# A vision block with a selective scan on eight cores: Softplus for both groups' steps, and a new order of work

### What is the reference?

```python
h = tok_ref(x, ...)                                  # patches @ conv_w + bias + position
h = concatenate([cls_tok for each image, h], axis=1)
h = h + attn_ref(layernorm(h), ...)
h = h + ffn_ref(layernorm(h), ...)

# attn_ref
xz = x @ W_in; x_inner, z = split(xz, 2)
x_conv = silu(conv1d(x_inner, conv_w, K=4) + conv_b)
Bm, Cm = split(x_conv @ W_x, 2)
delta = softplus(x_conv @ W_dt + b_dt)
A = -exp(A_log)
def step(h, inp):
    x_t, d_t, B_t, C_t = inp
    h = exp(d_t[:, :, None] * A) * h + (d_t * x_t)[:, :, None] * B_t[:, None, :]
    return h, einsum('bds,bs->bd', h, C_t)
y = (scan(step) + D * x_conv) * silu(z)
out = layernorm(y @ W_out) * gamma + beta

# ffn_ref: bitlinear quantises x per token to 8 bits and w to -1, 0, 1
up, gate = split(bitlinear(x, w_in, g_in), 2)
y = bitlinear(silu(gate) * up, w_out, g_out)
```

### What does the change do?

Group 1's steps are made by ScalarE's Softplus out of PSUM, as group 0's are; clamp, Exp, Ln and maximum are no longer called. The C rows of tile 0 are written to DRAM and loaded back ahead of the write of the embeddings. States of block (0, 1) are now summed in pairs and those of (2, 2) no longer are. VectorE weighs units 4 and 8 too. Group 1's product of step and input goes from VectorE to GpSimd, the copies of the turned inputs and of one turned B from ScalarE to VectorE. The order lists and the PSUM banks are new, some products of group 1 stand in other places, and the filler products (`warm`) ahead of the tail's products have other counts. The diff, with parts of the TensorE list left out:

```diff
--- before.py
+++ after.py
@@ -94,7 +94,7 @@
 
 
 SPLIT_SUMS = {(2, 2): ((0, 1), (2,))}
-PAIRED = {(0, 0), (0, 2), (0, 3), (1, 1), (2, 0), (2, 2)}
+PAIRED = {(0, 0), (0, 1), (0, 2), (0, 3), (1, 1), (2, 0)}
 PE_MADE = {(1, 2), (2, 1), (2, 2), (1, 0), (1, 1), (2, 0)}
 TURNED = sorted({t for t, _ in PE_MADE})
 C_SELECTED = {(0, 0)}
@@ -103,8 +103,8 @@
 HALVED = {NT - 1}
 D_BY_PE = {0}
 ZEROED = [t for t in range(NT) if t not in D_BY_PE]
-DVE_WEIGHED = {10, 13, 25, 27}
-SOFTPLUS = {0}
+DVE_WEIGHED = {4, 8, 10, 13, 25, 27}
+SOFTPLUS = {0, 1}
 
 
 def sum_parts(t, i):
@@ -130,104 +130,101 @@
 
 SP_ORDER = ['in0', 'in1', 'x10', 'x11', 'wi', 'tap1', 'tap2', 'tap0', 'tap3', 'dtx', 'raw1', 'raw2', 'wo', 'rows']
...
-    9: [("conv", 1, 0, 2), ("conv", 1, 1, 2), ("conv", 1, 2, 2), ("conv", 1, 3, 2), ("conv", 1, 4, 2),
-        ("conv", 1, 5, 2), ("conv", 1, 6, 2), ("conv", 1, 7, 2), ("conv", 1, 8, 2), ("conv", 1, 9, 2),
-        ("conv", 1, 10, 2), ("w", 9, 0, 1)],
-    10: [("w", 10, 0, 4)],
-    11: [("conv", 1, 11, 2), ("z", 0, 0, 5), ("z", 1, 0, 0), ("dt", 1, 0, 3), ("selB", 0, 3, 5), ("bT", 1, 0, 0),
-        ("bT", 2, 0, 2), ("dterm", 0, 0, 7), ("bc", 1, 0, 6), ("w", 11, 0, 0)],
-    12: [("sum", 0, 0, 7), ("sum", 1, 0, 7), ("turnu", 1, 0, 3), ("turnu", 2, 0, 1), ("sum", 2, 0, 7), ("w", 12, 0, 3)],
...
+    1: [("selC", 0, 0, 1), ("z", 0, 0, 6), ("selB", 0, 1, 7), ("w", 1, 0, 3)],
+    2: [("conv", 1, 0, 4), ("w", 2, 0, 1)],
+    3: [("selB", 0, 2, 5), ("w", 3, 0, 0)],
+    4: [("w", 4, 0, 3)],
+    5: [("conv", 1, 1, 4), ("w", 5, 0, 1)],
+    6: [("w", 6, 0, 0)],
+    7: [("w", 7, 0, 7)],
+    8: [("conv", 1, 2, 4), ("conv", 1, 3, 4), ("conv", 1, 4, 4), ("conv", 1, 5, 4), ("conv", 1, 6, 4),
+        ("conv", 1, 7, 4), ("conv", 1, 8, 4), ("conv", 1, 9, 4), ("conv", 1, 10, 4), ("conv", 1, 11, 4),
+        ("z", 1, 0, 2), ("dt", 1, 0, 4), ("bc", 1, 0, 5), ("bT", 1, 0, 1), ("selB", 0, 3, 4), ("w", 8, 0, 0)],
+    9: [("w", 9, 0, 3)],
+    10: [("w", 10, 0, 6)],
+    11: [("dterm", 0, 0, 7), ("sum", 0, 0, 7), ("turnu", 1, 0, 1), ("turnu", 2, 0, 5), ("sum", 1, 0, 7),
+        ("bT", 2, 0, 1), ("sum", 2, 0, 7), ("w", 11, 0, 2)],
+    12: [("w", 12, 0, 3)],
...
-    len(UNITS): [("sum", 7, 0, 7), ("out", 1, 0, 1), ("turn1", 0, 0, 0), ("sum", 8, 0, 7), ("sum", 9, 0, 7),
-        ("sum", 10, 0, 7), ("gate", 0, 0, 2), ("up", 0, 0, 5), ("out", 2, 0, 3), ("warm", 6, 0, 7),
-        ("turn1", 1, 0, 4), ("warm", 2, 0, 7), ("gate", 1, 0, 0), ("warm", 2, 0, 7), ("up", 1, 0, 1),
...
+    len(UNITS): [("dterm", 2, 0, 7), ("out", 1, 0, 1), ("turn1", 0, 0, 2), ("sum", 7, 0, 7), ("sum", 8, 0, 7),
+        ("sum", 9, 0, 7), ("sum", 10, 0, 7), ("gate", 0, 0, 4), ("up", 0, 0, 2), ("out", 2, 0, 6), ("warm", 4, 0, 7),
+        ("turn1", 1, 0, 3), ("warm", 4, 0, 7), ("up", 1, 0, 3), ("gate", 1, 0, 0), ("warm", 6, 0, 7),
...
 DVE_BEFORE = {
     0: [("first_moments", 0), ("normalise", 0), ("first_moments", 1), ("normalise", 1), ("first_moments", 2),
-        ("normalise", 2), ("make_u", 0, 1), ("make_eye", 0), ("split_bc", 0), ("x_inner", 1, 0), ("make_w", 0),
-        ("make_w", 1)],
-    1: [("keep_c", 0, 0)],
-    2: [("make_w", 2)],
+        ("normalise", 2), ("make_eye", 0), ("make_u", 0, 1), ("split_bc", 0), ("x_inner", 1, 0), ("make_w", 0),
+        ("keep_c", 0, 0)],
+    1: [("make_w", 1), ("make_w", 2)],
     3: [("make_w", 3), ("make_w", 4)],
     5: [("make_w", 5)],
-    6: [("make_w", 6), ("make_w", 7)],
+    6: [("weigh_state", 4), ("make_w", 6), ("make_w", 7)],
     8: [("make_w", 8)],
-    9: [("clamp_delta", 1, 0), ("make_w", 9), ("keep_b", 1), ("make_w", 10), ("make_w", 11), ("make_delta", 1, 0),
-        ("split_bc", 1), ("make_u", 1, 0)],
-    12: [("weigh_state", 10)],
-    15: [("scan_out", 0), ("weigh_state", 13)],
-    16: [("d_term", 1)],
-    17: [("out_moments", 0)],
+    9: [("weigh_state", 8), ("split_bc", 1), ("make_w", 9), ("keep_b", 1), ("make_w", 10), ("make_w", 11)],
+    10: [("keep_uT", 1)],
+    12: [("keep_uT", 2), ("weigh_state", 10)],
+    13: [("keep_b", 2)],
+    14: [("scan_out", 0), ("weigh_state", 13)],
+    16: [("out_moments", 0)],
+    17: [("d_term", 1)],
     18: [("out_normal", 0)],
-    25: [("weight_scales", 0), ("scan_out", 1), ("first_scales", 0)],
-    29: [("weigh_state", 25)],
-    len(UNITS): [("out_moments", 1), ("weigh_state", 27), ("out_normal", 1), ("scan_out", 2), ("first_scales", 1),
-        ("first_eps", 0), ("ffn_gate", 0), ("out_moments", 2), ("quantise_first", 1), ("out_normal", 2),
-        ("first_scales", 2), ("quantise_first", 2), ("first_eps", 1), ("ffn_gate", 1), ("ffn_amax", 0),
-        ("second_scales", 0), ("first_eps", 2), ("ffn_gate", 2), ("ffn_amax", 1), ("second_scales", 1),
-        ("second_rest", 0), ("ffn_amax", 2), ("second_scales", 2), ("final", 0), ("quantise_second", 2, 1),
-        ("second_rest", 2), ("keep_second", 2, 1), ("final", 1), ("final", 2)],
+    26: [("weight_scales", 0), ("weigh_state", 25), ("scan_out", 1), ("first_scales", 0)],
+    len(UNITS): [("weigh_state", 27), ("out_moments", 1), ("first_rest", 0), ("out_normal", 1), ("scan_out", 2),
+        ("first_scales", 1), ("first_rest", 1), ("quantise_first", 1), ("ffn_gate", 0), ("out_moments", 2),
+        ("first_eps", 0), ("out_normal", 2), ("first_scales", 2), ("quantise_first", 2), ("ffn_gate", 1),
+        ("first_eps", 1), ("first_eps", 2), ("ffn_amax", 0), ("second_scales", 0), ("ffn_gate", 2), ("ffn_amax", 1),
+        ("second_scales", 1), ("second_rest", 0), ("ffn_amax", 2), ("second_scales", 2), ("final", 0),
+        ("quantise_second", 2, 1), ("second_rest", 2), ("keep_second", 2, 1), ("final", 1), ("final", 2)],
 }
 ACT_BEFORE = {
-    0: [("normal_T", 0), ("keep_embedding", 0), ("normal_T", 1), ("keep_embedding", 1), ("x_inner", 0, 0),
+    0: [("keep_embedding", 0), ("normal_T", 0), ("normal_T", 1), ("keep_embedding", 1), ("x_inner", 0, 0),
         ("x_inner", 0, 1), ("x_inner", 0, 2), ("conv_silu", 0, 0), ("conv_silu", 0, 1), ("conv_silu", 0, 2),
         ("normal_T", 2), ("softplus", 0, 0), ("softplus", 0, 1), ("softplus", 0, 2)],
-    9: [("conv_silu", 1, 0), ("z_silu", 0), ("z_silu", 1)],
-    10: [("keep_b", 2), ("softplus", 1, 0)],
-    13: [("keep_uT", 1)],
-    19: [("keep_uT", 2)],
-    21: [("weight_sums", 0), ("weight_sums", 1), ("weight_sums", 2), ("keep_residual", 0), ("d_term", 2),
-        ("quantise_first", 0), ("weight_round", 0), ("weight_round", 1), ("weight_level", 0), ("weight_level", 1),
-        ("weight_round", 2), ("weight_level", 2), ("keep_first", 0), ("gate_silu", 0), ("keep_first", 1),
-        ("keep_residual", 1), ("sum_squares", 0), ("gate_silu", 1), ("keep_residual", 2), ("keep_first", 2),
-        ("sum_squares", 1), ("gate_silu", 2), ("quantise_second", 0, 0), ("sum_squares", 2), ("keep_second", 0, 0),
+    9: [("conv_silu", 1, 0), ("z_silu", 0), ("z_silu", 1), ("softplus", 1, 0)],
+    21: [("keep_residual", 0), ("weight_sums", 0), ("weight_sums", 1), ("weight_sums", 2), ("weight_round", 0),
+        ("quantise_first", 0), ("d_term", 2), ("weight_round", 1), ("weight_level", 0), ("weight_round", 2),
+        ("weight_level", 1), ("weight_level", 2), ("keep_first", 0), ("gate_silu", 0), ("keep_first", 1),
+        ("keep_residual", 1), ("gate_silu", 1), ("sum_squares", 0), ("keep_first", 2), ("sum_squares", 1),
+        ("gate_silu", 2), ("quantise_second", 0, 0), ("sum_squares", 2), ("keep_residual", 2), ("keep_second", 0, 0),
         ("quantise_second", 1, 0), ("quantise_second", 2, 0), ("keep_second", 1, 0), ("keep_second", 2, 0)],
     len(UNITS): [],
 }
 POOL_BEFORE = {
-    0: [("root_x", 0), ("spread_d", 0), ("root_x", 1), ("root_x", 2), ("make_u", 0, 0), ("add_beta", 0),
-        ("add_beta", 1), ("add_beta", 2), ("make_u", 0, 2)],
+    0: [("root_x", 0), ("root_x", 1), ("root_x", 2), ("make_u", 0, 0), ("make_u", 0, 2), ("spread_d", 0),
+        ("add_beta", 0), ("add_beta", 1)],
+    1: [("add_beta", 2)],
     3: [("steepen", 0)],
-    9: [("widen_b", 1)],
-    12: [("widen_b", 2)],
+    8: [("make_u", 1, 0), ("widen_b", 1)],
+    13: [("widen_b", 2)],
     16: [("root_a", 0)],
     18: [("root_f", 0)],
-    29: [("root_a", 1)],
-    len(UNITS): [("first_rest", 0), ("root_f", 1), ("first_rest", 1), ("root_a", 2), ("weigh", 0), ("root_f", 2),
-        ("first_rest", 2), ("root_2", 0), ("weigh", 1), ("root_2", 1), ("weigh", 2), ("root_2", 2), ("second_rest", 1)],
+    len(UNITS): [("root_a", 1), ("root_f", 1), ("root_a", 2), ("weigh", 0), ("root_f", 2), ("first_rest", 2),
+        ("root_2", 0), ("weigh", 1), ("root_2", 1), ("weigh", 2), ("root_2", 2), ("second_rest", 1)],
 }
 
 
@@ -430,9 +427,6 @@
         def parts_before(g, part):
             return sum(len(p) for p in PARTS[:g]) + part
 
-        def clamped_before(g, part):
-            return sum(len(p) for h, p in enumerate(PARTS[:g]) if h not in SOFTPLUS) + part
-
         def chunks(ap, n):
             return ap.rearrange("p (c n) -> p c n", c=n)
 
@@ -465,12 +459,6 @@
```

(57 more changed lines are left out.)

### Where does the old version spend its time?

One profiled execution on the slowest core, in us unless ns is written; L12 is line 12 of the kernel. 1 busy time (PEld: TensorE's weight loads), 2 busy tenths in 40 slices (PEclk: granted clock), 3 DMA queues, 4 the chain that ended last, 5 costly groups with the idle time before them and its releaser, 6 DMA issues.

```text
span 99.8 us, 1926 instructions; the slowest of 8 cores (97.5 to 99.8 us)
## 1 busy us (share of the span) xinstructions
PE 91.2 (91%) x588; PEld 76.3 (76%) x588; DVE 69.7 (70%) x157; ACT 64.5 (65%) x166; POOL 60.4 (61%) x88
## 2 busy tenths in 40 slices
PE   5995999998989999999989999999999899499960
PEld 5994979997979999997654577665758688388950
DVE  1021321000179999999999999999999998998970
ACT  4001127104899999899999999991089971278730
POOL 6323520000162796999669878989999954568800
PEclk9999999999999999999999999999999999999997
DMA  0979999999603053000028700000000000000011
GB/s 6 290 194 291 261 366 337 327 333 306 271 7 86 11 173 113 0 0 7 8 68 235 276 31 0 0 0 0 0 7 0 0 3 0 0 0 3 0 38 52
DMA packets 3420, 10.23 MB, mean 102 GB/s; under 512 B 433, under 2 KB 1505, under 8 KB 3282
## 3 DMA queue, kind: packets, MB, share of 16 engines
q1 hardware_dynamic: 3392, 10.07, 31.9%
q10 hardware_dynamic: 18, 0.03, 0.1%
HBM read 9.67 MB, written 0.44 MB: 101 GB/s over the span
## 4 chain that ended last, share of the span: by engine, by line
PE 46%; ACT 20%; DVE 17%; DMA 8%; issue 5%; SPq 0%; DVEq 0%; ACTq 0%
ACT dec L727 17%; PE ps L1196 16%; DVE rings L957 8%; DMA head<-first 8%; PE ps L1128 6%; PE ps L1208 4%; PE ps L1170 4%; PE ps L1145 3%; PE ps L1337 3%; PE ps L1274 2%; DVE wq L1053 2%; PE ps L1346 1%; DVE rings L973 1%; PE ps L1240 1%; PE ps L1148 1%
## 5 line engine op out<-in xcount | busy, mean ns | idle before, releaser
L566 POOL TENSOR_TENSOR rings<-rings,Cs 128x408 f32<-128x408 f32 (+2 forms) x26 | 27.8, 1081 | 5.7 <-DVE rings L957 3.4
L727 ACT ACTIVATE dec<-dlt,A 128x96 f32<-128x96 f32 (+1 forms) x96 | 28.7, 388 | 0.0
L957 DVE TENSOR_TENSOR_SCAN rings<-dec,ps 128x408 f32<-128x408 f32 (+2 forms) x26 | 26.4, 1043 | 0.2
L1274 PE MATMUL ps<-rings,ident 128*128 128x255 f32 (+3 forms) x76 | 17.9, 378 | 0.5 <-DVE rings L979 0.3
L1274 PEld LDWEIGHTS ps<-rings,ident 128*128 128x128 f32 x76 | 13.4, 189 | 5.2 <-issue 2.9
L1196 PE MATMUL ps<-xinT,cw 128*128 128x128 f32 (+2 forms) x144 | 16.8, 277 | 0.0
L1196 PEld LDWEIGHTS ps<-xinT,cw 128*128 128x128 f32 x144 | 16.5, 191 | 0.1
L1128 PE MATMUL ps<-ones 128*128 128x128 f32 x90 | 14.5, 316 | 1.1 <-DVE ones L814 1.1
L1306 PE MATMUL ps<-cw 85*128 85x425 f32 (+1 forms) x36 | 14.9, 545 | 0.0
L1128 PEld LDWEIGHTS ps<-ones 128*128 128x128 f32 x90 | 13.7, 229 | 1.5 <-DVE ones L814 1.1
L876 DVE TENSOR_TENSOR u<-dlt,xc 128x136 f32<-128x136 f32 (+1 forms) x2 | 2.3, 1139 | 11.9 <-ACT dlt L688 11.8
(11 more groups left out here) (140 smaller groups left out, 130.4 us busy)
## 6 DMA issues: line engine op xcount, KB each, us to landing
cw<-conv_w SPq DMA_DIRECT2D x4, 576.0 KB, 12.6
Cs<-c_rows SPq DMA_DIRECT2D x2, 680.0 KB, 6.6
raw<-f_in SPq DMA_DIRECT2D x1, 1024.0 KB, 18.5
wdx<-w_dtx SPq DMA_DIRECT2D x1, 720.0 KB, 16.2
Cs<-c_rows SPq DMA_DIRECT2D x1, 612.0 KB, 4.9
wi<-w_in SPq DMA_DIRECT2D x1, 576.0 KB, 10.5
row<-rows SPq DMA_DIRECT2D x1, 544.0 KB, 19.6
head<-first SPq DMA_DIRECT2D x1, 525.5 KB, 7.6
```

The lines of the kernel that those rows point to most:

```text
L566: product = pool.tensor_tensor(h, h, flat(Cs[t][:, s0:s0 + ns, :]), ALU.mult)
L727: last = act.activation(to, src, ACT.Exp, scale=A[:, c, s:s + 1])
L957: dve.tensor_tensor_scan(w if k in DVE_WEIGHED else ring[k % RING][:, 0:n], flat(dec[g][:, c, TILES_OF[g].index(t), s0:s0 + ns, :]), w, 0. ...
L1274: last = pe.matmul(bank(b, nc_ * M[t], P, cs[0] * M[t]), ident[:], h[:, :, r * M[t]:(r + 1) * M[t]], start=False, stop=(end and r == left ...
```

### How long did it take before?

| what | before |
|---|---|
| time, median of 3 executions | 101.3 us (101.22 to 101.93) |
| the profiled execution: its time | 101.64 us |
| the profiled execution: span of its slowest core | 99.8 us |
| spans of the 8 cores | 97.5 to 99.8 us |
| PE busy | 91.2 us (91%) |
| DVE (VectorE) busy | 69.7 us (70%) |
| ACT (ScalarE) busy | 64.5 us (65%) |
| POOL (GpSimd) busy | 60.4 us (61%) |
| table loads of ScalarE | 7, mean 1,283 ns |
| DVE busy in 50 to 58, 58 to 66, 66 to 74 us | 7.97, 7.72, 7.96 of 8 us |
| ACT busy in the same stretches | 8.00, 8.00, 2.91 of 8 us |
| chain that ended last | PE 46%, ACT 20%, DVE 17%, DMA 8%, issue 5% |

### Did it help?

Faster: a run takes 1.5% less time than it did.

The kernel after takes 99.44 us (median of 4 executions, 98.86 to 99.97) against 101.37 us of the kernel before. The ratio is 0.985, with a 95% interval of 0.980 to 0.990. In a later comparison on the chip of the last three runs it was 0.983 (0.978 to 0.988). In the profiled execution (99.12 us) the slowest core's span is 97.4 us, against 99.8 us. Some executions, whatever the kernel, are a few per cent slower, with a lower granted clock on some cores; the ratios are taken over the others.

The account below looks back on a forecast made before the run. The prediction took VectorE to bound the kernel where the change acts. From 101.3 us, plus 0.6 us for a longer loop, minus 1.0 us at the end, it forecast 100.9 us, with a range of 99.3 to 102.5 us.

Parts of the forecast that it names:

- within 1%: Whole kernel: its time stays within 1% of the kernel before; chance 0.43.
- the case that came: Whole kernel: faster by over 1%; chance 0.36.
- VectorE bounds the loop.: From the first product to a step's last scan, VectorE is busy almost without a gap; ScalarE's decays nearly keep pace.
- The pacing of the decays: ScalarE's decays in the loop, the second group's last ending at 64.6 us before: their pacing hardly moves.
- The loop grows by 0.6 us: VectorE ahead of the last scan: 3.6 us removed and 4.2 us added, so the loop grows by about 0.6 us.
- the weighing of units 4 and 8: Work added to VectorE in the loop: per unit a product of 0.60 and pair sum of 0.91, together 3.0 us.
- The product of step and input: Group 1's product in the loop, going from VectorE to GpSimd: takes 1.86 us off VectorE.
- unit 27's pair sum: VectorE, right before TensorE's last sums: 0.91 us falls away, part of the 1.0 us gain at the end.
- the earlier start of the last sums on TensorE: At the end: about 20 products instead of 12, the first starting earlier; part of the 1.0 us gain.
- The slower case: Group 1's steps come later behind two table loads, decays of units 9 to 20 start some 1.5 us later: 102.5 us.
- The earlier C rows: Tile 0's C rows, written and loaded back earlier: buy little, as the scans don't wait for them.

Follow-up runs that it names:

- the last three runs: The kernel after unchanged (0.983), the kernel before with only tile 1's quantising moved (0.987), and the kernel after with the tail of before (1.042).

### Why the kernel got faster, and where the prediction was right and wrong

The main cause is a collision that went away. Before, VectorE's quantising of tile 1 in the tail (85x192, SBUF to SBUF) stood behind the moments of tile 2, just where GpSimd ran its root and its weighing of 102x512. It took 1.62 us on each of the 8 cores. It ended at 86.16 us on the slowest core, 0.11 us behind the end of that weighing. The new order runs it ahead of the first feed-forward product, where GpSimd stands idle and it takes 0.31 us. The tail, the stretch from the last scan to the end, fell from 19.92 to 18.62 us in the mean over the cores, and the kernel from 101.4 to 99.4 us (ratio 0.985). Moving this one step in the kernel before, and nothing else, gave 0.984 and 0.987; putting it back in the kernel after, with two more filler products on TensorE ahead of it, gave 1.0025. Of the 1.9 us of gain 1.3 us are this. Another 0.47 us is in the loop, the stretch from VectorE's first product of B to the end of its last scan, in the mean over the cores of one trace. No run left the quantising in its place and moved GpSimd's operations instead.

The Trainium skill, page "SBUF — State Buffer", section "Who interferes with whom", says that VectorE and GpSimd share a pair of ports as an exclusive lock, and that VectorE needs it with two SBUF inputs or in a two-port mode, which a `tensor_scalar` can enter. The traces agree: with the quantising put back it ended 0.12 us after GpSimd's operation, and the product of two SBUF tensors, when it was put back on VectorE, ended 0.43 us after GpSimd's. The mode in which the quantising ran is seen in no trace.

- **The forecast of the time.** I said 100.9 us, 99.3 to 102.5 us; it is 99.44 us. The direction and the range held; the gain, forecast at 0.4 us, was 1.9 us. The time lies 0.14 us inside the lower end of the range, and "within 1%" had been given a larger chance (0.43) than the case that came (0.36). That the time fell inside the range is in part luck, as the next points show: the loop moved the other way, and the tail's gain was forecast from a cause that gave nothing.
- **"VectorE bounds the loop."** It did: it is busy 7.85 of 8 us from 50 to 58 us after the change too. The pacing of the decays hardly moved, as I had said: the last of the second group ends at 64.68 us, against 64.63 us. The kernel before with Softplus alone showed that ScalarE's queue is as close a bound: 1.77 us less on VectorE, no gain in the kernel (1.000), because scan 12 waited 0.8 to 1.6 us for a copy behind the extra table load.
- **The loop grows by 0.6 us: the mis-sized term.** The loop shrank by 0.47 us in the mean over the cores. Its mean over the cores is 46.39 to 46.61 us in the three traces of kernels with the old loop unchanged, and 46.02 to 46.23 us in the four with the new one. I charged the weighing of units 4 and 8 with 3.0 us. It measured 1.88 us (0.56 + 0.37 and 0.58 + 0.37). The 0.91 us that I had taken for a pair sum was a row in which VectorE waited for GpSimd (called at 78.82 us, GpSimd's product ended at 79.52 us, the sum at 79.72 us); by itself a sum of this kind takes 0.37 us. The product of step and input was the same mistake the other way: 1.86 us on the slowest core, about 0.6 us by itself and 0.92 us in the mean over the cores. With these sizes the sum still gives a longer loop: removed 0.89 + 0.88 + 0.92 = 2.69 us, added 1.88 + 2 x 0.53 + 0.14 = 3.08 us. What the sum did not hold is the waiting of rows that the change leaves alone: unit 10's pair sum took 0.83 us in the mean over the cores before and 0.38 us after, the product with D of tile 1 0.61 and 0.42 us. The last 0.2 us is open. I read waits as durations because they stand in the trace as busy time.
- **The tail: about the right sum, for the wrong reason.** I said 1.0 us from unit 27's pair sum and the earlier start of the last sums on TensorE, about 20 products; the tail gained 1.30 us, by the quantising. The kernel before with only the quantising moved still has that pair sum and the old last sums, and its tail was 18.46 to 18.63 us, as short as that of the kernel after. The pair sum did go, and the last sums became 36 products, but they end 4.31 us behind the last scan on the slowest core, against 4.33 us before. From the end of the last scan to the gate of tile 2's scan output VectorE needed 4.41 us against 4.46 us on the slowest core: it took over two small steps from GpSimd and waited 0.26 us for a root and 0.27 us for TensorE's 36 products. From there to the end of tile 2's quantising it needed 5.81 us against 7.02 us, and the 1.31 us less for the quantising of tile 1 make up that difference of 1.21 us. The 1.62 us row was in the trace; I had put its step down as reordering.
- **The slower case, group 1's steps too late behind two table loads.** It did not come: the steps were ready at 44.74 us on the slowest core, against 47.36 us, and scan 9 started 17.5 us behind the first product of B, against 18.2 us in the mean before. The table load cost 1.28 us as I said, and the next activation started 0.02 us after it. The Trainium skill, page "ScalarE: Activation LUTs", section "What ACT_TABLE_LOAD costs", adds 1.38 us of drain to each switch; between the last Softplus (43.84 + 0.90) and the first decay (46.06) lie 1.32 us in all, so the measurement decides against that for this kernel.
- **What stays open.** How much the new loop is worth in the kernel's time. By the stretches it is 0.47 us in the mean and up to 1.9 us on one core, where the product with D of tile 1 had taken 1.44 instead of 0.40 us; by the times, 0.983 against 0.987 for the kernel before with the one step moved, it isn't resolved. The earlier C rows were not tried alone.

### What carries over to other kernels?

Before a row's duration goes into a sum, compare it with the other rows of the same shape: one quantising at 1.62 us and its twin at 0.32 us in the same trace are a wait, and the end of the neighbour engine's operation 0.1 us ahead names it. Place VectorE's SBUF-to-SBUF steps where GpSimd stands idle, and look for them first at the end of the kernel, where nothing hides them. When work is taken from one engine, follow the queue of the engine that it goes to: what stands behind it there, here the copy of the turned inputs, can give the gain back.

### What did the hardware show that was not expected?

- A waiting VectorE instruction was passed over. In the kernel before its quantising was called at 84.54 us, while GpSimd's root ran from 84.26 to 84.82 us; GpSimd's weighing, recorded from 84.79 us, went ahead, and VectorE ended at 86.16 us, 0.11 us after it. By these times it waited for both.
- The collision can cost GpSimd as well. Where VectorE's product of step and input came first (0.58 us, on three cores of the kernel before), GpSimd's pair sum took 0.92 to 0.99 us instead of 0.62 us.
- TensorE's clock stood at its upper level behind gaps of 1.49 to 1.51 us on all 8 cores of the kernel before and of the one with the quantising put back and two more fillers (12 filler products ahead of the gap), and fell to about 0.50 behind a gap of 1.96 us (8 ahead) on six of eight cores. The fall cost 1.6 us on those cores, more than the collision that had opened the gap. The length of the gap does not settle it. With the new loop and the tail of before, the clock stayed up behind gaps of 1.78 to 1.81 us in the tail of all 8 cores (12 filler products ahead). In the loop of the same trace it fell to 0.50 to 0.56 on three cores, behind gaps of 1.30, 1.69 and 1.71 us, and stayed up on the other five behind gaps of 1.59 to 1.71 us.
